# Attention steps in groups of two behind every second expert step, in a fused attention and mixture-of-experts layer

### What is the reference?

```python
def attn(xn):                      # 16 heads of 128
    q, k, v = split_heads(xn @ W_qkv.T)
    q, k = rms_norm(rope(q)), rms_norm(rope(k))
    p = softmax(causal(q @ k.T / sqrt(128)))
    return merge_heads(p @ v) @ W_o.T

def ffn(xn):                       # 32 experts, inner width 768, top 4
    w = normalized_top4(softmax(xn @ gate))
    g, u = split(xn @ gate_up_proj[e])           # for each expert e
    return sum_e(w[e] * ((u * silu(g)) @ down_proj[e]))

xn = layernorm(x)
out = x + attn(xn) + ffn(xn)
```

### What was edited?

The list of steps is made by `schedule()`. The expert steps other than TX, all but the last eight, are slots: 440 of them. Before, each slot was followed by as many attention steps as keep them even over the slots, which is one step behind most slots and none behind some. Now only every second slot (and the last one) is followed by attention steps, by all that were due up to there. The order of the attention steps among themselves and of the expert steps among themselves stays.

```diff
@@ schedule()
     for i, st in enumerate(exp):
         out.append(st)
-        if i in slots:
+        if i in slots and (slots.index(i) % 2 == 1 or i == slots[-1]):
             upto = LEAD + -(-(slots.index(i) + 1) * (len(att) - LEAD) // len(slots))
             out += att[pos:upto]
             pos = upto
```

### What did one profiled run look like?

The page is one execution under the profiler, slowest core; times in us unless marked ns, Lnnn a source line. Parts: engine busy times, 40 slices in busy tenths (PEclk is TensorE's granted clock), DMA queues, the critical chain, the costliest instruction groups (busy, mean ns, idle before and its releaser), DMA issues.

```text
span 2497.9 us, 39938 instructions; the slowest of 8 cores (2467.8 to 2497.9 us)
## 1 busy us (share of the span) xinstructions
PE 2113.8 (85%) x12899; PEld 1203.1 (48%) x12899; DVE 942.2 (38%) x2005; ACT 992.1 (40%) x1967; POOL 543.7 (22%) x645
## 2 busy tenths in 40 slices
PE   3488989888998889988998899889988899888591
PEld 3454446444564456444644465445644474444240
DVE  6723331434233432433243423342243324342187
ACT  5834442435334442544244533444353425352000
POOL 0012222222222122222222222212222222222000
PEclk9689999999999999999999999999999999998895
DMA  9969999999999999999999999999999999999999
GB/s 279 205 119 168 180 178 169 164 183 178 182 177 168 176 177 169 175 181 180 178 180 178 178 183 167 173 181 177 180 176 181 179 179 178 183 183 227 257 280 316
DMA packets 109847, 469.78 MB, mean 188 GB/s; under 512 B 49872, under 2 KB 54096, under 8 KB 79952
## 3 DMA queue, kind: packets, MB, share of 16 engines
q0 software_dynamic: 92304, 386.20, 87.9%
q1 hardware_dynamic: 12608, 67.15, 8.5%
q10 hardware_dynamic: 4736, 13.88, 1.4%
HBM read 1373.13 MB, written 83.89 MB: 583 GB/s over the span
## 4 chain that ended last, share of the span: by engine, by line
PE 56%; DMA 26%; DVE 6%; ACT 4%; issue 4%; DVEq 2%; another core or an unknown queue 2%; ACTq 1%; SPq 0%; POOL 0%; POOLq 0%
DMA ring<-wall 21%; PE PM L554 19%; PE PA L476 11%; PE PM L576 11%; PE PA L444 8%; DMA y4b<-y_scr 3%; DMA xstage<-x_tiles 2%; DVE resid L1100 1%; PE PM L533 1%; PE PA L522 1%; ACT sl L687 1%; PE PA L509 1%; PE PA L494 1%; PE PA L496 1%
## 5 line engine op out<-in xcount | busy, mean ns | idle before, releaser
L554 PE MATMUL PM<-ring,xT 128*128 128x384 bf16 x4096 | 722.1, 331 | 55.4 <-DMA ring<-wall 47.0
L554 PEld LDWEIGHTS PM<-ring,xT 128*128 128x128 bf16 x4096 | 401.2, 99 | 338.6 <-issue 82.0
L576 PE MATMUL PM<-ring,hT 128*128 128x512 bf16 x1536 | 403.7, 418 | 56.6 <-DVE hT L1162 29.0
L1184 POOL DMA_INDIRECT ring<-wall,widx x192 | 197.3, 1028 | 765.1 <-PE PM L554 398.0
L476 PE MATMUL PA<-xnT,wring 128*128 128x512 bf16 x1536 | 347.4, 379 | 0.0
L685 ACT ACTIVATE sl<-gs 128x192 f32<-128x192 f32 x256 | 92.9, 363 | 592.9 <-DVE gs L1066 592.9
L576 PEld LDWEIGHTS PM<-ring,hT 128*128 128x128 bf16 x1536 | 157.8, 105 | 268.1 <-issue 135.8
L1066 DVE TENSOR_SCALAR gs<-PM 128x192 f32<-128x192 f32 x256 | 91.3, 357 | 431.0 <-PE PM L554 429.5
L1073 DVE TENSOR_TENSOR gs<-gs,sl 128x192 f32<-128x192 f32 x256 | 91.9, 359 | 418.2 <-ACT sl L689 418.2
L1179 POOL DMA_DIRECT2D ring<-wall x190 | 107.0, 563 | 636.8 <-PE PM L576 300.0
L444 PE MATMUL PA<-wring,xnT 128*128 128x256 bf16 x2048 | 237.3, 275 | 6.5 <-DMA wring<-watt 6.5
(11 more groups left out here) (145 smaller groups left out, 1942.9 us busy)
## 6 DMA issues: line engine op xcount, KB each, us to landing
ring<-wall POOLq DMA_DIRECT2D x190, 1536.0 KB, 19.7
y4b<-y_scr SPq DMA_DIRECT2D x16, 2048.0 KB, 18.2
wring<-watt POOLq DMA_DIRECT2D x56, 512.0 KB, 13.7
xstage<-x_tiles SPq DMA_DIRECT2D x16, 1024.0 KB, 27.2
resid<-x_tiles SPq DMA_DIRECT2D x1, 8192.0 KB, 59.8
out<-resid ACTq DMA_DIRECT2D x16, 512.0 KB, 18.4
xn_scr<-xn_tmp ACTq DMA_DIRECT2D x8, 512.0 KB, 20.9
ao_scr<-atst SPq DMA_DIRECT2D x32, 128.0 KB, 12.8
```

Source lines behind the costliest of these rows:

```text
L554: mm = tensor.matmul(out=PM[bank][:, 0:384], lhsT=xT[b % 2][:, k * P:(k + 1) * P], rhs=buf[:, k * 384:(k + 1) * 384], start=(k == 0), stop ...
L576: mm = tensor.matmul(out=PM[bank][:], lhsT=hT[:, j * P:(j + 1) * P], rhs=buf[:, j * 1024 + c * 512: j * 1024 + (c + 1) * 512], start=(j == ...
L1184: gpsimd.indirect_dma_start(out=ring[n % NR][:], out_offset=None, in_=wall_d[:], in_offset=bass.IndirectOffsetOnAxis(ap=widx[:, i * 33 + e ...
```

### How fast was the old version?

| what | before |
|---|---|
| median of 3 runs | 2497.0 us |
| the profiled execution's own time | 2499.54 us |
| its span on the slowest core | 2497.9 us |
| TensorE matmul busy | 2113.8 us (85%) |
| VectorE busy | 942.2 us (38%) |
| ScalarE busy | 992.1 us (40%) |
| GpSimd busy | 543.7 us (22%) |
| moved by DMA | 469.78 MB, mean 188 GB/s |

### Faster or slower?

The edit cost 8.8% of the run time.

| what | before | after |
|---|---|---|
| median of 10 runs | 2498.46 us | 2716.49 us |
| ratio of after to before | | 1.0876, 95% interval 1.0855 to 1.0896 |
| span of the profiled execution | 2497.9 us | 2713.4 us |
| TensorE busy, matmuls | 2113.8 us (85%) | 2170.1 us (80%) |
| DMA, mean over the span | 188 GB/s | 173 GB/s |

The change made the kernel 218 us slower. 212.6 us of that stand ahead of the output projection, in the stretch of attention and expert steps. In some runs of most kernels here one die had a lower clock and the time was several per cent longer; the ratios, the profiles and the times of the edited kernels leave those runs out, while the medians of the kernel before and of the changed one are over all runs, which moves them by less than 2 us.

A forecast was written before the change was run, and what follows sets the result against it. The prediction took TensorE, working strictly in program order, to bound the kernel's long middle part. Its terms, 240 + 35 - 100 = 175 us, less about 32 us, gave +143 us: 2640 us, range 2575 to 2710 us.

The forecast's parts named there:

- Close attention steps: Some 176 attention steps directly behind another expose round trips to ScalarE and VectorE: 162 us plus 78 us, 240 us.
- 85 score boundaries: Where masked probabilities of scores just made are awaited: 1.9 us each, 162 us; up to 2.7 us, behind down projections 1.5 us.
- The other boundaries: Projection behind projection waits about 1 us for one copy, a head's two closing steps more; value steps nothing: 78 us.
- Waits behind HT: Attention's waits behind HT are given back: 64.3 us in two rows shown, about 100 us with smaller ones.
- HT right before its down projection: Down projection waits about 1 us for hT's copy and signals, 64 times, 64 us; 29.0 us already waited: +35 us.
- The clock: TensorE's granted clock may be a little higher; no separate size given.
- Weight waits that vanish: Slower TensorE gives ring loads more time: up to some 50 us of weight waits can vanish.
- The rival: Transfers set the pace, waits fall within their time, waits behind HT end: within 2%, about 2510 us; chance 0.10.

### Why the direction was right and the size was not

The main cause of the measured outcome: TensorE works strictly in the order of the list, and putting attention steps directly behind one another left their round trips to ScalarE and VectorE uncovered. TensorE's waits inside attention rose from 101.1 us to 225.5 us, the largest term of the loss. When only the probability-times-value products were moved one step later, so that a pair no longer waits for what it has just scored, these waits fell by 68.2 us and the kernel by 67 us of the 192 us that the change cost in the same call; the same edit with steps one by one gained nothing (1.0017). The rest is read from the sum below.

The forecast was 2640 us, +143 us; measured were 2716.5 us, +218 us, just above the range that ended at 2710 us. The profiled spans differ by 215.5 us, and the terms of TensorE's time (waits inside attention, for hT, for a bank or hidden block, for weights, and matmul busy time) account for it: 225.5 − 101.1 + 88.0 + 16.4 − 70.9 + 56.3 = 214.2 us. Two steps of the forecast failed: the wait for the transposed hidden block (hT), put at +35 us, was +88.0 us, and the clock, put at nothing or a gain, fell, with +56.3 us of matmul busy time. One by one:

- **Close attention steps, 240 us forecast.** The mechanism was right, and the total of 225.5 us nearly so, but the parts were not; that they cancel is luck. The forecast had 162 us at 85 score boundaries, 1.9 us each. In the timeline, the waits for probabilities were 72 us behind gate-up products, where ScalarE first has to end their SiLU chain, three operations one behind the other (33 waits, 2.2 us each), and 41 us behind down projections (45 waits, 0.9 us each, where I had estimated 1.5 us): 113 us together. The other boundaries, projections waiting for their squares above all, cost another 113 us instead of 78 us.
- **Waits behind HT (the transpose of the hidden block) given back, 100 us forecast.** The 101.1 us of before are gone, but only about 76 us of them stood behind HT; some 25 us stood behind other expert steps, mostly gate-up products. The 64.3 us of the two rows that were read as all behind HT were about 50 us there. So the amount was right partly by luck.
- **HT right before its down projection, +35 us forecast: mis-sized.** It cost +88.0 us (29.0 to 117.0 us, 64 times). I priced the wait at about 1 us, the copy of hT and its signals, from a place where VectorE was free. It was 1.83 us on average: VectorE takes its work in the order of the list too, and at 1260.3 us, for one, the copy had to stand behind an attention multiplication that was itself waiting for ScalarE. In the 20 of the 64 cases where the copy began 0.1 us after the transposes the wait was 0.93 us, about as priced; over all 64 the copy began 1.0 us after them. With HT put before the down projection and attention kept one by one the wait was even 2.5 us, 161.7 us in all, and the kernel, with 41.4 us of attention waits given back, 36 to 42 us slower than before. With the groups moved to the other half of the slots it was 24.8 us in all, and the kernel took 2666.7 us instead of 2720.0 us, though its waits inside attention rose by 81.3 us.
- **The clock, forecast "a little higher": wrong in sign.** The mean granted clock fell from 0.943 to 0.927. Matmul busy time, at the same number of products, rose by 56.3 us; not all of that is clock, as the modelled ends of products overlap less where gaps stand between them. After 6.83 us with 2.06 us of work the clock stood at 0.50, and 12 products took 5.28 us instead of 2.75 us. Filling the waits of the changed kernel with useless products raised the clock to 0.960 and took 67 us off the time. Here lies the largest gap in the reasoning: I had taken waits as time in which an engine rests, but on TensorE they also slow the work behind them.
- **Weight waits that vanish, about 32 us counted: mis-sized the other way.** 70.9 us vanished (72.3 to 1.4 us). The likely reason is the one forecast, that a slower TensorE gave every load of the weight ring enough time; the mean DMA rate fell from 188 to 173 GB/s.
- **Not in the sum at all: +16.4 us** of waits for a PM bank or hidden block that the SiLU chain and the multiplications behind it still held (10.3 to 26.7 us), where a down projection now follows a gate-up product more closely.

The rival, that transfers set the pace and hide the waits, would have ended at 2510 us. It names something real, but it is worth only the 72.3 us that TensorE waited for weights; once they were gone (1.4 us left), a further wait had nothing left to hide behind.

What stays open: how the 56.3 us of busy time divide between clock and modelled ends, how much of the loss the clock would give back if the kernel before were filled as well, and why the kernel before took 2528.3 and 2529.9 us in the calls of the experiments instead of 2498.5 us while the changed one hardly differed (2720.0 and 2716.5 us).

### What carries over to other kernels?

In an engine that works in order, count for each step what stands between it and its producer, not the average load: 176 close boundaries at about 1.3 us on average were 225.5 us here, with no arithmetic changed. Price a copy or an evacuation by what its engine has in its list ahead of it, not by its own length (1.83 us, not 1 us). And where TensorE's waits grow, add a term for the clock: its busy share fell from 85% to 80% although its busy time rose, so neither figure alone tells the direction. "Trainium Kernel Development and Optimization" of the Trainium skill, in "Performance Expectations", calls matmul busy time a bad metric of how close a kernel is to roofline, as matmuls are pipelined, and names MFU (the share of peak arithmetic) and the busy share of weight loads as good ones. This trace agrees: for the same work weight loads were busy 1203.1 us before and 1205.7 us after, a share that fell from 48% to 44%.

### What was unexpected in the hardware?

TensorE's granted clock fell to 0.50 behind a stretch whose longest single wait was 2.68 us, with some work between the waits. Useless products of over 150 us in such places made the kernel 67 us faster (2720.0 to 2653.2 us), clock 0.926 to 0.960. And the same kernel's time differs between calls, not alike for each kernel: the one before took 2498.5 us in one and 2528.3 us in another, the changed one 2716.5 and 2720.0 us.
